# Attention scratch in DRAM: rows of keys and queries at a pitch of 5 KB instead of 4 KB

## The chip, the cores and the metric

The kernel runs on one NeuronCore of a Trainium2 chip. The metric is the device time of one execution in microseconds (us). Engines are named as in the profile: PE (TensorE matmul), PEld (its weight load), DVE (VectorE), ACT (ScalarE), POOL (GpSimd), SP (SyncE, which here only issues DMAs and waits).

## What is computed

Sixteen sequences of 256 rows and 256 columns go through four layers: a conditioned layer norm block, one of three routed MLPs, a transformer block with 16 heads and an external attention bias, and a rotation. Only the attention layer is touched. Cut to what matters:

```python
q = (x @ Wq + bq).reshape(B, S, N_HEAD, HEAD_DIM).transpose(0, 2, 1, 3)   # B=16, S=256, 16 heads of 16
k = (x @ Wk + bk).reshape(B, S, N_HEAD, HEAD_DIM).transpose(0, 2, 1, 3)
scores = jnp.einsum('bhqd,bhkd->bhqk', q / math.sqrt(HEAD_DIM), k)
scores = scores + attention_bias                 # (16, 16, 256, 256) float32
scores = jnp.where(src_mask, -jnp.inf, scores)
probs = jax.nn.softmax(scores, axis=-1)
ctx = jnp.einsum('bhqk,bhkd->bhqd', probs, v)
```

## The kernel before

The program runs its stages one after the other: the conditioning vectors, the first two layers (four sequences in flight), the attention of all 16 sequences (`attention`, lines 801 to 1346), and the feed-forward part with the rotation. Every engine has an instruction stream of its own, written out by hand, and they meet at semaphores.

**Precision.** Keys and queries are each split into a high and a low part (`k_part`, `q_part`, lines 832 and 833: 128 partitions x 2 parts x 2 chunks of 128 features x 256 positions, so 4 KB in each partition). A score is the sum of three products (high x high, high x low, low x high), and one matmul of 96 rows does all three: `k_stack` and `q_stack` hold three strips of 32 partitions (`K_TERMS`, `Q_TERMS`, line 811), one strip for each term, with two heads of 16 features in a strip. In `k_stack` the two heads of a pair lie in separate columns, with zeros in the other half of the strip.

**The way through DRAM.** To get from `k_part` (128 features over the partitions) to the strips, the values go through DRAM. Per sequence, SP issues:

- `write_keys` and `write_queries` (lines 936 and 940): one DMA of 512 KB each from `k_part` to `k_rows` and from `q_part` to `q_rows`, 128 rows of 4 KB.
- `stack_keys(m)` (line 947) for each chunk `m`: six DMAs of 64 KB, each 64 rows of 1 KB into 16 partitions of `k_stack`.
- `stack_queries(m)` (line 954): three DMAs of 128 KB, each 128 rows of 1 KB into 32 partitions of `q_stack`.

A row of 1 KB is 256 positions of one feature, one part and one chunk. In DRAM, one feature's 4 KB are the row of that feature in the scratch, so that rows which one such DMA reads lie 4 KB apart.

**Order on SP.** All DMAs of the attention stage are issued by SP into one queue, in the order of `loads` (lines 975 to 1002): the next sequence's x (`copy_x`, 256 KB), bias group 0 (`load_bias`, 1 MB as 1024 rows of 1 KB into 128 partitions), `write_keys`, `write_queries`, `stack_keys(0)`, bias group 1, `stack_queries(0)`, bias group 2, `stack_keys(1)`, `stack_queries(1)`, bias group 3. Ahead of them stand waits: `write_keys` waits for the low part of the keys, `stack_keys(0)` for the score matmuls that still read the first half of the stacks and for `k_out`, the landing of `k_rows`; `stack_queries(0)` for `q_out`.

**Order on PE.** `scores` (line 1087) runs 16 matmuls of 96 x 512 for a sequence, six slots ahead of their use. At the first and the ninth of them PE waits for `stacked[0]` and `stacked[1]`, the landings of the two halves. Between them stand the transposes of the probabilities (line 1100), the matmuls with the values (line 1114) and the projections of the next sequence (lines 379 to 381). POOL adds the mask to each bias group (line 1332), DVE adds the bias to the scores (line 1268), ACT takes the exponential (line 1182).

Of the kernel before, what the change touches and what calls it, by code (L numbers as in the profile page):

```python
# [13 lines left out]
F32 = mybir.dt.float32  # L14
# [9 lines left out]
P = 128  # L24
B = 16
S = 256
D = 256
TC = S // P
DC = D // P
# [6 lines left out]
HD = D // NH  # L36
# [38 lines left out]
def build_program(nc, a, out):  # L75

    with ExitStack() as whole:
# [32 lines left out]
        with ExitStack() as ctx:  # L110
            t["ff"] = sb("w_ff", [P, 2, DC * FF + FC * D], F32R, ctx)
            attention(nc, a, t, ps)
            feed_forward(nc, a, t, ps, out)
# [257 lines left out]
def wait_apart(eng, semaphore, count):  # L371

    eng.wait_ge(semaphore, count)
    eng.nop(nofuse=True)
# [426 lines left out]
def attention(nc, a, t, ps):  # L801
# [7 lines left out]
    STRIP = 2 * HD  # L809
# [13 lines left out]
    with ExitStack() as ctx:  # L823
        def sb(name, shape, dt=F32):
            return ctx.enter_context(nc.sbuf_tensor(name, shape, dt))

        def sem(name):
            return ctx.enter_context(nc.semaphore(name))
# [3 lines left out]
        q_part = sb("b_q", [P, 2, DC, S], F32R)  # L832
        k_part = sb("b_k", [P, 2, DC, S], F32R)
        q_stack = sb("b_q_stack", [TERMS * STRIP, NH // 2, S], F32R)
        k_stack = sb("b_k_stack", [TERMS * STRIP, NH // 2, 2, S], F32R)
        q_rows = nc.dram_tensor("q_rows", [P, 2, DC, S], F32, kind="Internal").ap()
        k_rows = nc.dram_tensor("k_rows", [P, 2, DC, S], F32, kind="Internal").ap()
        v_ones = [sb(f"b_v{l}", [P, TC, NH, VW]) for l in range(LANES)]
        bias = sb("b_bias", [P, GROUPS, GH, TC, S])
        mask8 = [sb(f"b_mask8{l}", [P, TC, S], U8) for l in range(LANES)]  # L840
# [20 lines left out]
        k_out, q_out = sem("b_k_out"), sem("b_q_out")  # L861
# [59 lines left out]
        @block.sync  # L921
        def _(sp):
            def load_bias(b, g):
                sp.dma_start(bias[:, g, :, :, :], a["fside_Bx16xSxS_0"][b, g * GH:(g + 1) * GH]
                             .rearrange("h (c p) k -> p h c k", p=P)).then_inc(bias_in[g], 16)

            def load_mask(b, l):
                sp.dma_start(mask8[l][:, :, :], a["mask"][b, 0].rearrange("(c p) k -> p c k", p=P)).then_inc(mask_in[l], 16)

            def copy_x(b):  # L930
                sp.dma_start(x_rows[:, :, :].rearrange("p (o c) d -> p o c d", o=1),
                             t["x3"][:, bass.ds(b, 1), :, :]).then_inc(x_in, 16)

            def write_keys(b):
                wait_apart(sp, q["k_lo"], b + 1)
                sp.dma_start(k_rows, k_part[:, :, :, :].bitcast(F32)).then_inc(k_out, 16)

            def write_queries(b):
                wait_apart(sp, q["q_lo"], b + 1)
                sp.dma_start(q_rows, q_part[:, :, :, :].bitcast(F32)).then_inc(q_out, 16)  # L940

            def stack_keys(m):
                for term, part in enumerate(K_TERMS):
                    for j in range(2):
                        lo = STRIP * term + HD * j
                        src = k_rows[:, part, m, :].rearrange("(n j d) s -> j d n s", j=2, d=HD)
                        sp.dma_start(k_stack[lo:lo + HD, IN_CHUNK * m:IN_CHUNK * (m + 1), j, :].bitcast(F32),
                                     src[j]).then_inc(stacked[m], 16)

            def stack_queries(m):  # L950
                for term, part in enumerate(Q_TERMS):
                    src = q_rows[:, part, m, :].rearrange("(n r) s -> r n s", r=STRIP)
                    lo = STRIP * term
                    sp.dma_start(q_stack[lo:lo + STRIP, IN_CHUNK * m:IN_CHUNK * (m + 1), :].bitcast(F32),
                                 src).then_inc(stacked[m], 16)

            copy_x(1)
            load_mask(0, 0)
            for g in range(2):
                load_bias(0, g)  # L960
            sp.wait_ge(once, LANES * 2 + 1)
            write_keys(0)
            write_queries(0)
            sp.wait_ge(k_out, 16)
            stack_keys(0)
            sp.wait_ge(q_out, 16)
            stack_queries(0)
            for g in range(2, GROUPS):
                load_bias(0, g)
            stack_keys(1)  # L970
            stack_queries(1)
            load_mask(1, 1)
            sp.dma_start(ff_raw[:, :], a["ff"][:, 0:FP]).then_inc(ff_in, 16)

            def loads(b, more=True):
                def next_bias(g):

                    wait_apart(sp, scored, 2 * FREE_SCORES + 2 * (UNITS * (b - 1)) + 2 * GU * (g + 1))
                    load_bias(b, g)

                if more:

                    wait_apart(sp, q["x_mm"], b + 1)
                    copy_x(b + 1)
                next_bias(0)

                wait_apart(sp, stacked[1], STACKED * b)
                write_keys(b)
                write_queries(b)

                wait_apart(sp, score_mm, UNITS * (b - 1) + UNITS // DC)
                wait_apart(sp, k_out, 16 * b + 16)
                stack_keys(0)
                next_bias(1)
                wait_apart(sp, q_out, 16 * b + 16)
                stack_queries(0)
                next_bias(2)

                wait_apart(sp, score_mm, UNITS * b)
                stack_keys(1)  # L1000
                stack_queries(1)
                next_bias(3)

            with sp.Fori(0, PAIRS - 1) as i:
                for l in range(LANES):
                    loads(LANES * i + (l + 1))

                    wait_apart(sp, q["mask"], LANES * i + (l + 1))
                    load_mask(LANES * i + (l + 2), l)

                wait_apart(sp, ff_lo, i + 1)
                sp.dma_start(ff_raw[:, :], a["ff"][:, bass.ds(FP * i + FP, FP)]).then_inc(ff_in, 16)
            loads(B - 1, more=False)
# [601 lines left out]
```

## Time and profile before

| | us |
|---|---|
| median of 3 runs (937.0 to 939.18) | 937.5 |
| the profiled execution: its own time | 934.42 |
| the profiled execution: its span, first to last instruction | 932.7 |
| PE busy in the span | 788.2 |
| DVE busy | 646.3 |
| ACT busy | 595.2 |
| POOL busy | 588.6 |

The span is cut into 40 slices of 23.3 us in the page's second part; the attention stage lies in slices 12 to 31, about 270 to 720 us. A DMA share is the mean busy share of 16 DMA engines, in which a packet that starts in a stretch counts with its whole time, so that it can stand a little above 1. A packet here is one row that a DMA moves.

### The profile page before, as it was taken

The page shows a single profiled execution, that of the slowest core. Times are in us where ns is not written, and L with a number is a line of the kernel's source. Part 1 is how long each engine was busy: PE and PEld are TensorE (multiplying, and loading weights), DVE is VectorE, ACT ScalarE, POOL GpSimd, SP SyncE. Part 2 cuts the span into 40 slices and gives each one's busy share as a digit, 9 for nine tenths or more (in the row PEclk, how much of TensorE's full clock was granted, in tenths as well). Part 3 has the DMA queues.
Part 4 walks back from the last instruction along what each step waited for, and adds up shares of the span by engine and source line. Part 5 has one row for each costly group of instructions (what it writes and reads, how often), then busy time and mean ns, then how long its engine had stood idle before and what let it go on. Part 6 is the DMA issues. An engine that isn't in the chain of part 4 may idle for free. (4 is left out here: it accounts for less than half of the span.)

```text
span 932.7 us, 20107 instructions
## 1 busy us (share of the span) xinstructions
PE 788.2 (85%) x5429; PEld 646.4 (69%) x5430; DVE 646.3 (69%) x2184; ACT 595.2 (64%) x1218; POOL 588.6 (63%) x464
## 2 busy tenths in 40 slices
PE   3679779788835788998989899899988599999996
PEld 2657667667634567776767777677765499999996
DVE  4357998998734678876878788787887555555542
ACT  2036555556315678886888888787878466666652
POOL 1124666666567677887788788787874155555553
PEclk9989989999968899998999999999999799999999
DMA  8600111100038988999999999999891000000000
GB/s 278 198 22 25 47 46 34 34 24 25 13 122 249 260 244 270 277 269 268 259 270 273 287 269 274 277 290 261 260 265 44 0 13 23 23 23 23 23 20 34
DMA packets 125760, 137.98 MB, mean 148 GB/s; under 512 B 12748, under 2 KB 115060, under 8 KB 125588
## 3 DMA queue, kind: packets, MB, share of 16 engines
q1 hardware_dynamic: 123668, 133.26, 48.3%
q10 hardware_dynamic: 1728, 3.15, 1.2%
q0 software_dynamic: 320, 1.05, 0.3%
q8 instruction: 20, 0.33, 0.2%
q14 instruction: 24, 0.20, 0.1%
HBM read 112.48 MB, written 21.00 MB: 143 GB/s over the span
## 5 line engine op out<-in xcount | busy, mean ns | idle before, releaser
L1332 POOL TENSOR_TENSOR b_bias<-b_bias,b_mask_sum 128x1024 f32<-128x1024 f32 x128 | 302.1, 2382 | 87.3 <-DMA b_bias<-in_fside_Bx16xSxS 84.2
L1182 ACT ACTIVATE b_prob<-b_prob,b_lowest 128x256 f32<-128x256 f32 x512 | 222.3, 502 | 8.7 <-DVE b_lowest L1268 8.7
L1268 DVE CUSTOM_DVE_ANT_0 b_prob<-ps,b_bias 128x256 f32<-128x256 f32 x512 | 190.5, 419 | 10.9 <-PE ps L1087 6.2
L1100 PE MATMUL ps<-ident,b_prob 128*128 128x128 f32 x1024 | 161.6, 281 | 15.1 <-ACT b_prob L1182 9.5
L1100 PEld LDWEIGHTS ps<-ident,b_prob 128*128 128x128 f32 x1024 | 127.8, 144 | 46.9 <-issue 15.2
L1087 PE MATMUL ps<-b_k_stack,b_q_stack 96*128 96x512 f32 x256 | 122.1, 479 | 34.6 <-DMA b_q_stack<-q_rows 28.7
L1189 ACT ACTIVATE b_pT<-ps 128x512 f32<-128x512 f32 x160 | 95.3, 596 | 61.4 <-PE ps L1100 58.8
L1276 DVE COPY b_pT<-ps 128x512 f32<-128x512 f32 x96 | 65.8, 686 | 30.5 <-PE ps L1100 30.3
L1087 PEld LDWEIGHTS ps<-b_k_stack,b_q_stack 96*128 96x128 f32 x256 | 50.2, 197 | 40.0 <-issue 27.2
L1498 DVE TENSOR_TENSOR c_act_part<-c_act,c_act_part 128x512 fp32r<-128x512 f32 x64 | 52.1, 828 | 31.1 <-ACT c_act_part L1461 31.1
L379 PE MATMUL ps<-w_ff,c_act_part 128*128 128x256 f32 x256 | 72.9, 285 | 0.0
L381 PE MATMUL ps<-w_ff,c_act_part 128*128 128x256 f32 x256 | 72.4, 283 | 0.0
L380 PE MATMUL ps<-w_ff,c_act_part 128*128 128x256 f32 x256 | 72.4, 283 | 0.0
L1114 PE MATMUL ps<-b_pT,b_v 128*32 128x256 f32 x1024 | 69.8, 391 | 0.6 <-DVE b_ctx L1288 0.6
L1531 POOL TENSOR_TENSOR x<-x,rows 128x512 f32 (+1 forms) x16 | 20.6, 1285 | 66.5 <-DVE c_norm L1482 66.5
L578 ACT ACTIVATE a_f<-a_v,shift,scale 128x256 f32<-128x256 f32 x64 | 34.9, 593 | 41.6 <-DVE a_v L701 41.4
L1458 ACT ACTIVATE c_act<-ps,vecs 128x512 f32<-128x512 f32 x64 | 44.2, 690 | 25.5 <-PE ps L381 25.2
L379 PE MATMUL ps<-c_h_part,w_ff 128*128 128x512 f32 x128 | 50.8, 397 | 2.6 <-DVE c_h_part L1489 2.6
L759 POOL TENSOR_TENSOR a_st<-a_st,halves 128x1 f32<-128x1 f32 x32 | 24.6, 768 | 44.2 <-DVE a_st L692 44.2
L380 PE MATMUL ps<-c_h_part,w_ff 128*128 128x512 f32 x128 | 50.5, 394 | 0.0
L381 PE MATMUL ps<-c_h_part,w_ff 128*128 128x512 f32 x128 | 50.3, 393 | 0.0
L380 PEld LDWEIGHTS ps<-w_ff,c_act_part 128*128 128x128 f32 x256 | 49.1, 192 | 0.3
(201 smaller groups left out, 1953.2 us busy)
## 6 DMA issues: line engine op xcount, KB each, us to landing
b_bias<-in_fside_Bx16xSxS SPq DMA_DIRECT2D x64, 1024.0 KB, 7.7
b_k_stack<-k_rows SPq DMA_DIRECT2D x192, 64.0 KB, 3.1
b_q_stack<-q_rows SPq DMA_DIRECT2D x96, 128.0 KB, 5.7
k_rows<-b_k SPq DMA_DIRECT2D x16, 512.0 KB, 5.8
q_rows<-b_q SPq DMA_DIRECT2D x16, 512.0 KB, 3.6
x_lane<-in_x SPq DMA_DIRECT2D x16, 256.0 KB, 2.7
out<-c_rot SPq DMA_DIRECT2D x16, 256.0 KB, 2.1
b_x_rows<-x SPq DMA_DIRECT2D x15, 256.0 KB, 6.1
```

The costliest lines, as they stand in the source:

```text
L379: pe.matmul(out, lhs[0], rhs[0], start=first, stop=False)
L380: pe.matmul(out, lhs[0], rhs[1], start=False, stop=False)
L381: return pe.matmul(out, lhs[1], rhs[0], start=False, stop=last)
L1087: pe.matmul(ps[:, S_BANK + x % 4, :], q_stack[:, pair, c * P:(c + 1) * P], k_stack[:, pair, :, :].rearrange("p j s -> p (j s)"), start=Tru ...
L1100: last = pe.transpose(ps[:, T_BANK + x % 2, j * P:(j + 1) * P], prob[:, x % NP_, j * P:(j + 1) * P], t["ident"][:, :])
L1114: last = pe.matmul(ps[VW * h:VW * (h + 1), V_BANK, 0:S], v_ones[l][:, kc, g * GH + h, :], pT[:, x // GU % 2, h, kc, :], start=(kc == 0), s ...
L1182: act.activation(prob[:, r, j * S:(j + 1) * S], prob[:, r, j * S:(j + 1) * S], ACT.Exp, bias=lowest[:, r, j:j + 1], scale=-1.0).then_inc(e ...
L1189: act.activation(pT[:, x // GU % 2, 2 * p:2 * p + 2, :, c * P:(c + 1) * P], ps[:, T_BANK + x % 2, :].rearrange("p (j c q) -> p j c q", j=2 ...
L1268: dve.tensor_tensor_reduce(prob[:, r, j * S:(j + 1) * S], ps[:, S_BANK + x % 4, j * S:(j + 1) * S], bias[:, g, 2 * p + j, c, :], -1.0, 3.0 ...
L1276: dve.tensor_copy(pT[:, x // GU % 2, 2 * p:2 * p + 2, :, c * P:(c + 1) * P], ps[:, T_BANK + x % 2, :].rearrange("p (j c q) -> p j c q", j= ...
L1332: pool.tensor_tensor(bias[:, g, :, c, :], bias[:, g, :, c, :], mask_sum[l][:, c:c + 1, :].to_broadcast([P, GH, S]), ALU.add).then_inc(bias ...
L1498: dve.tensor_tensor(a_part[:, 1, m, :], act_[:, m, :], a_part[:, 0, m, :].bitcast(F32), ALU.subtract).then_inc(ff_lo, 1)
```

## The change

The two DRAM scratch tensors get rows of 5 KB (five pieces of 256 float32) for each of the 128 partitions; the fifth piece is neither written nor read. The write DMAs address the first 4 KB of each row; the reads address the same pieces, now 5 KB apart. The number, order, sizes and waits of all instructions on all five engines are the same, and no byte more is moved: a DMA that wrote 128 rows of 4 KB one behind the other now writes them with 1 KB left out between them.

```diff
-        q_rows = nc.dram_tensor("q_rows", [P, 2, DC, S], F32, kind="Internal").ap()
-        k_rows = nc.dram_tensor("k_rows", [P, 2, DC, S], F32, kind="Internal").ap()
+        q_rows = nc.dram_tensor("q_rows", [P, 2 * DC + 1, S], F32, kind="Internal").ap()
+        k_rows = nc.dram_tensor("k_rows", [P, 2 * DC + 1, S], F32, kind="Internal").ap()
 ...
-                sp.dma_start(k_rows, k_part[:, :, :, :].bitcast(F32)).then_inc(k_out, 16)
+                sp.dma_start(k_rows[:, 0:2 * DC, :], k_part[:, :, :, :].rearrange("p h m s -> p (h m) s").bitcast(F32)).then_inc(k_out, 16)
 ...
-                sp.dma_start(q_rows, q_part[:, :, :, :].bitcast(F32)).then_inc(q_out, 16)
+                sp.dma_start(q_rows[:, 0:2 * DC, :], q_part[:, :, :, :].rearrange("p h m s -> p (h m) s").bitcast(F32)).then_inc(q_out, 16)
 ...
-                        src = k_rows[:, part, m, :].rearrange("(n j d) s -> j d n s", j=2, d=HD)
+                        src = k_rows[:, DC * part + m, :].rearrange("(n j d) s -> j d n s", j=2, d=HD)
 ...
-                    src = q_rows[:, part, m, :].rearrange("(n r) s -> r n s", r=STRIP)
+                    src = q_rows[:, DC * part + m, :].rearrange("(n r) s -> r n s", r=STRIP)
```

## Rows read from the trace of the kernel before

**Rows 1.** The page: span, DMA share in 40 slices, DMA issues with microseconds to landing.
```profile
span 932.7 us, 20107 instructions
...
DMA  8600111100038988999999999999891000000000
...
b_bias<-in_fside_Bx16xSxS SPq DMA_DIRECT2D x64, 1024.0 KB, 7.7
b_k_stack<-k_rows SPq DMA_DIRECT2D x192, 64.0 KB, 3.1
b_q_stack<-q_rows SPq DMA_DIRECT2D x96, 128.0 KB, 5.7
k_rows<-b_k SPq DMA_DIRECT2D x16, 512.0 KB, 5.8
q_rows<-b_q SPq DMA_DIRECT2D x16, 512.0 KB, 3.6
```

**Rows 2.** Busy time by stretch, three sequences in the middle of the attention stage.
```profile
core 0: us, PE busy (x) PEld busy (x) DVE busy (x) ACT busy (x) POOL busy (x), PEclk, DMA share, GB/s
...
480.00:507.00 27.00, 24.02 (x211) 18.76 (x209) 21.18 (x87) 22.12 (x52) 23.50 (x13) 1.00 0.95 275
507.00:534.00 27.00, 24.14 (x210) 18.68 (x208) 22.33 (x93) 23.67 (x56) 21.69 (x11) 1.00 0.95 279
534.00:560.00 26.00, 23.93 (x208) 18.71 (x208) 20.82 (x85) 21.69 (x52) 22.32 (x13) 1.00 0.96 277
```

**Rows 3.** Waits, 270 to 700 us: total, times, longest.
```profile
POOL b_bias L1332 <- DMA b_bias<-in_fside_Bx16xSxS: 83.1, 46, 5.6
...
PE ps L1087 <- DMA b_q_stack<-q_rows: 28.7, 14, 5.2
```

**Rows 4.** The timeline of PE: two first score matmuls of a sequence.
```profile
482.38 0.50 PE L1087 MATMUL ps<-b_k_stack,b_q_stack 96*128 96x512 f32 x1 [2.11 <-DMA b_q_stack<-q_rows]
...
507.82 0.50 PE L1087 MATMUL ps<-b_k_stack,b_q_stack 96*128 96x512 f32 x1 [0.62 <-DMA b_q_stack<-q_rows]
```

**Rows 5.** The timeline of SP, one sequence: issue start, duration, DMA.
```profile
488.70 0.38 SPq L924 DMA_DIRECT2D b_bias<-in_fside_Bx16xSxS  x1
491.53 0.35 SPq L936 DMA_DIRECT2D k_rows<-b_k  x1
495.28 0.35 SPq L940 DMA_DIRECT2D q_rows<-b_q  x1
497.03 2.67 SPq L947 DMA_DIRECT2D b_k_stack<-k_rows  x6
500.00 0.41 SPq L924 DMA_DIRECT2D b_bias<-in_fside_Bx16xSxS  x1
500.51 1.52 SPq L954 DMA_DIRECT2D b_q_stack<-q_rows  x3
502.38 0.41 SPq L924 DMA_DIRECT2D b_bias<-in_fside_Bx16xSxS  x1
506.63 2.66 SPq L947 DMA_DIRECT2D b_k_stack<-k_rows  x6
509.33 1.38 SPq L954 DMA_DIRECT2D b_q_stack<-q_rows  x3
511.02 0.40 SPq L924 DMA_DIRECT2D b_bias<-in_fside_Bx16xSxS  x1
```

**Rows 6.** Busy time by stretch: short stretches of that sequence; last columns DMA share, GB/s.
```profile
498.00:500.80 2.80, 2.80 (x29) 2.13 (x22) 2.49 (x9) 2.41 (x6) 2.50 (x3) 1.00 0.50 140
502.20:504.20 2.00, 2.00 (x24) 1.51 (x26) 2.00 (x7) 1.69 (x5) 2.00 (x1) 1.00 1.06 373
510.20:512.40 2.20, 2.20 (x27) 1.53 (x27) 2.03 (x11) 2.20 (x6) 1.84 (x2) 1.00 1.15 197
495.60:497.40 1.80, 1.30 (x9) 0.99 (x9) 1.76 (x8) 1.78 (x5) 1.63 (x2) 1.00 0.80 328
...
505.00:507.00 2.00, 2.00 (x19) 1.88 (x17) 0.87 (x3) 0.40 (x2) 1.49 (x2) 1.00 0.98 240
```

**Rows 7.** Waits of SP's queue, 290 to 700 us: total, times, longest.
```profile
SPq L374 <- PE ps L1087: 44.1, 14, 4.6
...
SPq L374 <- DMA k_rows<-b_k: 25.9, 12, 4.5
```

## The prediction

> **What bounds the kernel now.** I read the page first, then the busy time by stretch, then the waits, then SP's timeline. The page shows that the change can act only on slices 12 to 31, where the scratch is used, and that the DMA share is highest there of all the kernel [rows 1]. The stretches say how full each engine is: a sequence takes 26 to 27 us, of which PE is busy 24, ACT and POOL 21 to 24, DVE 21 to 22, and the DMA share is 0.95 [rows 2]. So PE and the DMA engines are both nearly full, and what a shorter transfer is worth is the time PE waits for one. That is small: PE waits for the stacks 28.7 us in 14 places, 2.05 us each [rows 3]. The places are the first score matmul of a sequence, for instance 2.11 us at 482.38 and 0.62 us at 507.82 [rows 4]. POOL's 83.1 us of waiting for bias groups [rows 3] cost by themselves nothing, since PE shows no wait for them.
>
> The chain to PE's wait is to be read in SP's timeline: the write of the keys is issued at 491.53; six key strips follow at 497.03, then a bias group at 500.00, and behind that the query strips at 500.51 [rows 5]. PE goes on at 507.82. SP waited for the landing of the key write 25.9 us in 12 places, and for the score matmuls 44.1 us in 14 [rows 7]; of the two it is the key write that holds the strips when PE is early. So two things of the change can move PE's wait: the time of the strip reads and that of the writes.
>
> **The change part by part.** *Instructions.* None is added, removed or moved, and no wait either: zero. SP's issue time of a strip is set by its count (six in 2.67 us [rows 5]), which stays.
>
> *The strip reads.* A sequence reads 12 x 64 KB and 6 x 128 KB, together 1.57 MB in rows of 1 KB. How slow are they? Three stretches of one sequence tell [rows 6], with the packet's time worked out as share x 16 engines x 1024 bytes / GB/s. From 502.20 to 504.20 a bias group alone is in the queue: 373 GB/s, 1.06 x 16 x 1024 / 373 = 47 ns for 1 KB. From 510.20 to 512.40, the second half's strips behind one another: 197 GB/s, 96 ns. From 498.00 to 500.80, the first half's key strips, each issued 0.44 us after the last, so that the queue runs empty between them: 140 GB/s at a share of 0.50, 59 ns. From 505.00 to 507.00, mostly the first half's query strips: 240 GB/s.
>
> So strips in a full queue run at half the speed of a bias group, with the same 1 KB rows. Two things differ between the two DMAs. One is the distance in DRAM between the rows that a DMA reads: 4 KB in the strips. The other is the destination: 16 or 32 partitions for a strip, 128 for a bias group. The change touches the first alone, so the question is which of them makes the 96 ns.
>
> Against the distance speak two rows. A bias group's own rows are not friendlier: by line 924 a partition's eight rows are 128 KB apart, thirty-two times 4 KB and a power of two as well, and its packets take 47 ns. And the key strips that run with gaps between them have the distance of 4 KB just the same, with 16 engines reading at once, and take 59 ns; the slowness comes when the queue is full, which is when many writes go to few partitions together. I therefore take the price of the 4 KB distance as zero, the row nearest to it being the bias group's 47 ns with rows at a distance that the change does not touch. The other end: all of the 96 ns above 47 is the distance, and the change takes it away.
>
> Two statements of the Trainium skill bear on this choice. "SBUF — State Buffer", section "Door 1: The DMA port swizzle", says that a DMA's speed follows from how many of the 16 ports into SBUF its partitions reach, that partitions 0 to 31 and 0 to 63 reach eight, and gives 189 and 196 GB/s for them against 328 for 128 partitions; the 197 GB/s of the strips [rows 6] agrees, and by that page the change brings nothing. "DMA: Bandwidth & Descriptors", section "Latency and other measured facts", says that copies slow down where the rows in HBM lie at a large power of two from each other, and that a few KB of padding restore them; its slow distances begin at 2 MiB, its list has 512 KiB as fast, and no run here shows either. Stretched to 4 KB it would be the first rival below.
>
> *The writes.* From 495.60 to 497.40 a query write moves 4 KB packets at 328 GB/s with a share of 0.80 [rows 6]: 0.80 x 16 x 4096 / 328 = 160 ns each, 128 / 16 = 8 for an engine, 1.28 us. Behind the change the destination has a hole of 1 KB after each 4 KB. No row shows such a write. The bound above: as if each KB had to be paid like a row of its own, 4 x 47 = 188 ns, so 8 x 28 = 0.22 us more for a write, 0.45 us for both. Below: a gain of the same size cannot be excluded, since rows spread over 640 KB may also meet less of the bias reads; I give it 0.2 us for both. I take zero, since the packet stays 4 KB and the 160 ns are already less than four rows of 1 KB. What covers it: the queries' write lands before its strips' turn comes behind the bias group; the keys' write has no cover, since SP waits for it.
>
> *Sum.* Zero + zero. The profiled execution, 934.42 us with a span of 932.7, would be repeated; it lies 3.1 us below the median of the timed runs, and as nothing is added I forecast the median, **937.5 us**. The runs of before spread by 0.23%, so some 2 us either way is what I allow this case: 935.6 to 939.4.
>
> **The rivals.** *The distance of 4 KB is what slows the strips.* Then in the second half 786 KB go at 373 instead of 197 GB/s, 2.11 instead of 3.99 us, and in the first half the query strips' 393 KB take 1.05 instead of 1.64 us; the first half's key strips are held by their issue. The query strips' 0.6 us act on PE's wait directly: 14 x 0.6 = 8.4 us, 929.1. The 1.9 us act as well as far as the queue stays full until the key write; both together, 2.5 us, are more than the mean wait of 2.05 us, so that all 28.7 us could go: 908.8 at most. Behind that PE's own 24 us a sequence are late next. For it: the 197 GB/s themselves, and that PE does wait for these strips. Against it: the 59 ns and the bias group's 128 KB. Chance 0.10 for the whole, between 909 and 929.
>
> *The distance is a part of it.* The strips' 59 ns with gaps against 47 ns leave 12 ns of 49 that the number of packets in the queue doesn't explain; if the distance makes those, a quarter of the above is won, 2 to 7 us: about 933, 930.5 to 935.5. Chance 0.14.
>
> *The holes slow the writes.* The mechanism: key write, `k_out`, SP's wait, key strips, bias group, query strips, PE's first score matmul. Each 0.1 us on the key write goes through to PE where SP waits for it, in 12 of 15 sequences. At the upper bound of 0.45 us a sequence for both writes, 15 x 0.45 = 6.8 us: 944. It decides the sign from 1.9 us on, 0.13 us a sequence, which is 16 ns more on each 4 KB packet of one write. For it: the destination is no longer one piece. Against it: packets keep their size, and the queries' write is covered. Chance 0.12, about 940.5, 939.5 to 944.
>
> *It doesn't do what it says.* If the rows of the scratch already lay apart in DRAM by another rule than their addresses, the time would be that of the forecast; it is counted there.
>
> **How the numbers follow.** No effect: 0.64, at 937.5 us. Faster 0.10 + 0.14 = 0.24; slower 0.12. About 0.2% (1.9 us) is what a measurement of this kernel can tell from no change. The range takes in the first case, the partial gain and half of the slow one: 930 to 941 us, which leaves out the whole gain (0.10) and the far half of the slow case (0.06).
>
> **What would show it.** If right: in the profile behind the change the second half's strips still run near 200 GB/s, the first half's key strips near 140; key strips land after about 3.1 us and query strips after 5.7, as now [rows 1]; PE's wait at line 1087 stays between 22 and 35 us. If the distance counts, the second half's strips go above 300 GB/s and that wait falls under 15 us. If the holes count, the 4 KB packets take 176 ns or more and SP's wait for the key write grows past 28 us. I'd be wrong above all if the narrow destination were only an attendant of the 197 GB/s: nothing in this trace reads widely spaced rows into few partitions, or closely spaced rows, so that the two are told apart by comparison alone.

## Result: 1% faster, where no effect was forecast

The changed kernel takes **928.35 us** (928.2 to 929.91, 4 runs) against 937.25 (936.15 to 939.18, 4 runs) for the kernel before: ratio 0.9897, 95% interval 0.9869 to 0.9924. Run again later beside the kernel before, it gave 931.59 against 938.73 us: 0.9933, 0.9908 to 0.9957. So the gain is real and lies between 7 and 9 us. The forecast was 937.5 us with 0.64 on no effect; 928.35 also lies 1.65 us below the range of 930 to 941.

The profile after the change is that of an execution of 929.91 us (before: 934.42). The page first, cut to the rows that answer to [rows 1]:

```profile
span 928.1 us, 20107 instructions
...
DMA  8600111100038898999999999999990000000000
...
b_bias<-in_fside_Bx16xSxS SPq DMA_DIRECT2D x64, 1024.0 KB, 7.5
b_k_stack<-k_rows SPq DMA_DIRECT2D x192, 64.0 KB, 3.1
b_q_stack<-q_rows SPq DMA_DIRECT2D x96, 128.0 KB, 5.8
k_rows<-b_k SPq DMA_DIRECT2D x16, 512.0 KB, 5.8
q_rows<-b_q SPq DMA_DIRECT2D x16, 512.0 KB, 3.3
```

Nothing here tells of a gain: instructions, sizes and the median times from issue to landing are those of before, the query strips' 5.8 us even 0.1 longer. The short stretches of one sequence answer to [rows 6]: the first half's key strips (495.00), then the second half's strips in a full queue (508.00).

```profile
core 0: us, PE busy (x) PEld busy (x) DVE busy (x) ACT busy (x) POOL busy (x), PEclk, DMA share, GB/s
...
495.00:498.20 3.20, 3.20 (x35) 2.26 (x32) 2.89 (x13) 2.82 (x7) 2.72 (x4) 1.00 0.45 133
508.00:511.00 3.00, 3.00 (x32) 1.90 (x31) 2.92 (x14) 2.85 (x7) 2.03 (x2) 1.00 1.17 194
```

133 and 194 GB/s where there were 140 and 197. So the large rival, in which the strips double their speed, is out at once. The waits (270 to 700 us) and two of PE's waits, which answer to [rows 3, 4]:

```profile
POOL b_bias L1332 <- DMA b_bias<-in_fside_Bx16xSxS: 79.1, 47, 6.0
...
PE ps L1087 <- DMA b_q_stack<-q_rows: 26.0, 15, 7.0
```

```profile
479.96 0.50 PE L1087 MATMUL ps<-b_k_stack,b_q_stack 96*128 96x512 f32 x1 [1.31 <-DMA b_q_stack<-q_rows]
506.50 0.50 PE L1087 MATMUL ps<-b_k_stack,b_q_stack 96*128 96x512 f32 x1 [1.72 <-DMA b_q_stack<-q_rows]
```

From 479.96 to 506.50 are 26.54 us, of which 1.72 is the wait: 24.82 us of PE's own time. In the kernel before, the next first score matmul after that of 507.82 came at 534.34:

```profile
534.34 0.50 PE L1087 MATMUL ps<-b_k_stack,b_q_stack 96*128 96x512 f32 x1 [1.71 <-DMA b_q_stack<-q_rows]
```

26.52 - 1.71 = 24.81. **A sequence takes 24.8 us plus PE's wait for the query strips**: worked out like this, 19 of the 22 sequences of the two profiles whose granted clock was 0.99 or more, which is practically the full 2.4 GHz, give 24.80 to 24.88 us. The wait is what the change can alter, and from 350 us on, behind the first sequences, it went from 19.2 us in 11 places

```profile
PE ps L1087 <- DMA b_q_stack<-q_rows: 19.2, 11, 2.8
```

to 15.8 us in 12:

```profile
PE ps L1087 <- DMA b_q_stack<-q_rows: 15.8, 12, 2.0
```

That is 3.4 us less, where the two spans differ by 4.6. But the wait is not all in which these two profiles differ. In the same stretch, before and after:

```profile
350.00:720.00 370.00, 337.13 (x2875) 261.02 (x2874) 291.60 (x1192) 308.65 (x724) 291.93 (x148) 0.98 0.89 259
350.00:720.00 370.00, 337.16 (x2927) 260.73 (x2926) 295.51 (x1205) 311.10 (x730) 293.15 (x149) 1.00 0.91 259
```

The mean granted clock was 0.98 before and 1.00 after, so a part of the kernel before ran at 1.2 GHz there. From the first score matmul of the fourth sequence to that of the last, 7.56 us were saved (320.94 and 313.38 us), of which only 2.2 are the wait and 5.4 PE's own time; outside this stretch the changed profile is the slower one. A second profile of the changed kernel (span 929.5 us) has the clock of the kernel before, 0.97 in both from 290 to 720 us. Its wait in the whole attention stage, against 28.7 us in [rows 3]:

```profile
PE ps L1087 <- DMA b_q_stack<-q_rows: 24.7, 12, 7.0
```

So at the same clock 4.0 us of waiting are gone, and the span is 3.2 us shorter. Nor does a higher clock go with a shorter time: three other executions of the changed kernel took 928.2 to 928.5 us with a mean clock of 0.937 to 0.941 over the span, less than the 0.960 of the profiled 929.91. The clock doesn't carry the gain.

### The profile page after: what moved, and what is told of

The parts are those of the page before. It is cut to its first block and busy times, and to the rows that moved or that the text cites. A ratio compares the mean times of both kernels' runs of the same rounds, so it can differ in the third digit from the quotient of the medians.

```text
span 928.1 us, 20107 instructions
## 1 busy us (share of the span) xinstructions
PE 785.3 (85%) x5429; PEld 644.3 (69%) x5430; DVE 646.2 (70%) x2184; ACT 594.4 (64%) x1218; POOL 588.2 (63%) x464
## 5 line engine op out<-in xcount | busy, mean ns | idle before, releaser
L1100 PE MATMUL ps<-ident,b_prob 128*128 128x128 f32 x1024 | 159.6, 279 | 14.8 <-ACT b_prob L1182 9.0
```

The source lines that it names most:

```text
L1100: last = pe.transpose(ps[:, T_BANK + x % 2, j * P:(j + 1) * P], prob[:, x % NP_, j * P:(j + 1) * P], t["ident"][:, :])
```

## Experiments

**1. The disputed cost by itself.** Groups of DMAs ahead of the attention stage, each behind the landing of the last, with rows 1, 4 and 5 KB apart into few and into all partitions, and writes with and without holes (the loops that issue them, cut):

```diff
+                at_4k = rows_1k.rearrange("(r f) k -> r f k", f=4)
+                at_5k = rows_1k[0:65535, :].rearrange("(r f) k -> r f k", f=5)
 ...
+                for view in (rows_1k, at_4k[:, 0, :], at_5k[:, 0, :]):
+                    narrow(view)
+                for view in (rows_1k, at_4k[:, 0, :], at_5k[:, 0, :]):
+                    wide(view)
+                writes(m4)
+                writes(m5)
```

> The kernel before, with eight groups of DMAs put ahead of the attention stage and a wait for all landings behind each: 12 DMAs of 256 KB in rows of 1 KB from the bias input into 32 partitions each (partitions 0 to 95 in turn, as the strips), with source rows 1 KB, 4 KB and 5 KB apart; 3 DMAs of 1 MB into 128 partitions, again 1, 4 and 5 KB apart; 6 writes of 512 KB in packets of 4 KB, rows 4 KB and then 5 KB apart. It takes some 100 us more than the kernel before, and only the eight groups are read. Narrow destination as the cause of the slow strips: about 200 GB/s in the first three groups alike, about 370 in the next three alike. Distance of 4 KB as the cause: 4 KB near 200 and 1 and 5 KB near 370, whatever the destination. Holes: the last two groups differ; without an effect both are near 390 GB/s.

Busy time by stretch, one stretch in each group, in that order (columns as above; last DMA share and GB/s):

```profile
272.00:284.00 12.00, 7.71 (x33) 6.83 (x32) 2.32 (x5) 2.96 (x5) 0.89 (x3) 0.50 1.12 206
289.00:301.00 12.00, 0.00 (x0) 0.00 (x0) 0.00 (x0) 0.00 (x0) 0.00 (x0) 0.50 1.12 206
306.00:318.00 12.00, 0.00 (x0) 0.00 (x0) 0.00 (x0) 0.00 (x0) 0.00 (x0) 0.50 1.12 209
322.50:330.00 7.50, 0.00 (x0) 0.00 (x0) 0.00 (x0) 0.00 (x0) 0.00 (x0) 0.50 1.06 351
333.50:341.00 7.50, 0.00 (x0) 0.00 (x0) 0.00 (x0) 0.00 (x0) 0.00 (x0) 0.50 1.09 357
345.00:352.50 7.50, 0.00 (x0) 0.00 (x0) 0.00 (x0) 0.00 (x0) 0.00 (x0) 0.50 1.10 357
355.00:362.00 7.00, 0.00 (x0) 0.00 (x0) 0.00 (x0) 0.00 (x0) 0.00 (x0) 0.50 1.02 405
364.00:371.00 7.00, 0.00 (x0) 0.00 (x0) 0.00 (x0) 0.00 (x0) 0.00 (x0) 0.50 1.02 404
```

Into 32 partitions 206, 206 and 209 GB/s; into 128 partitions 351, 357 and 357; writes 405 and 404. The two kinds of group also differ in the size of a DMA, 256 KB against 1 MB. That isn't what halves the speed: early in the kernel before, loads of 256 KB in rows of 1 KB into 128 partitions (of x and of a weight) ran at 349 GB/s:

```profile
24.00:26.00 2.00, 2.00 (x11) 2.00 (x11) 0.00 (x0) 0.00 (x0) 0.00 (x0) 1.00 1.10 349
```

So the narrow destination is the cause of the strips' half speed, the distance isn't, and holes cost a write nothing. That was the prediction's choice, and it is shown for these DMAs. But the kernel did get faster, so what is left is smaller than what this could tell, or not in rows read from another tensor.

**2. Which tensor, or the place.** Three kernels, each a part of the change: both scratch tensors a quarter longer with rows still 4 KB apart (if the two lie one behind the other in DRAM, which no trace tells, the keys' scratch then begins 128 KB later, as in the changed kernel); 5 KB for the keys alone; 5 KB for the queries alone.

```diff
-        q_rows = nc.dram_tensor("q_rows", [P, 2, DC, S], F32, kind="Internal").ap()
+        q_rows = nc.dram_tensor("q_rows", [P * 5 // 4, 2, DC, S], F32, kind="Internal").ap()[0:P]
```

> The kernel before with both scratch tensors a quarter longer (160 rows of 4 KB, of which 128 are used): size and place in DRAM as in the changed kernel, rows 4 KB apart as before. If place or size of the scratch makes the gain: ratio to the kernel before near 0.990. If the distance of the rows makes it: 1.000, within 0.002.

> Keys alone in rows of 5 KB, queries at 4 KB. If the gain comes from what PE waits for last, the query strips and their write: near 1.000. If each tensor's share of the DMA time counts: near 0.995. If the write of the keys, on which SP waits, makes it: near 0.990.

> Queries alone in rows of 5 KB, keys at 4 KB. If the gain comes from the query strips and their write: near 0.990. If each tensor's share counts: near 0.995. If the keys make it: near 1.000.

Ratios: **place** 0.9984 (0.9959 to 1.001), **keys5** 0.9994 (0.9968 to 1.002), **queries5** 0.9922 (0.9893 to 0.995). All of the gain is in the queries, and the keys' distance counts for nothing that can be told, nor do the longer tensors.

**3. Real strips, and reading apart from writing.** Groups with the query strips' own shape and order of parts, alone and between bias groups; and three kernels that write one pair of scratch tensors and read another, so that written and read distances can differ (the pair that is read is written for the first sequence alone):

```diff
-                        src = k_rows[:, part, m, :].rearrange("(n j d) s -> j d n s", j=2, d=HD)
+                        src = k_read[:, DC * part + m, :].rearrange("(n j d) s -> j d n s", j=2, d=HD)
 ...
-                    src = q_rows[:, part, m, :].rearrange("(n r) s -> r n s", r=STRIP)
+                    src = q_read[:, DC * part + m, :].rearrange("(n r) s -> r n s", r=STRIP)
```

> The kernel before, with groups of DMAs put ahead of the attention stage, a wait for all landings behind each; only the groups are read. They use the query strips' own shape (128 KB, 128 rows of 1 KB into 32 partitions, 4 rows each) and scratch tensors of their own, written once. First three groups, 24 strips one behind another: rows 4 KB apart with the real order of parts, in which two strips in a row read the same rows; rows 5 KB apart in the same order; rows 4 KB apart, each strip of a term from a scratch of its own, so that nothing is read twice in a row. Then six groups, 4 KB and 5 KB apart in turn: bias group, three strips, bias group, three strips, bias group. If reading rows at 4 KB twice in a row is slow: first group longer than the other two, by 10% or more. If the distance acts only where the strips stand between bias groups: first three alike at 200 GB/s, and the later groups at 5 KB shorter by some 0.8 us (0.4 us for each set of three). If neither: all alike within 0.2 us, and the gain must come from what the scratch's writes do.

24 strips in a row, a stretch in each of the first three groups (4 KB; 5 KB; 4 KB with nothing read twice in a row):

```profile
279.00:290.00 11.00, 1.63 (x12) 1.43 (x12) 1.57 (x3) 1.63 (x2) 0.00 (x0) 0.80 1.11 222
295.00:306.00 11.00, 0.00 (x0) 0.00 (x0) 0.00 (x0) 0.00 (x0) 0.00 (x0) 0.50 1.08 231
310.00:321.00 11.00, 0.00 (x0) 0.00 (x0) 0.00 (x0) 0.00 (x0) 0.00 (x0) 0.50 1.13 223
```

222, 231 and 223 GB/s: from first issue to last landing 16.17, 15.16 and 16.01 us, so 5 KB is 6% quicker and reading rows twice doesn't matter. Between bias groups, the third strip landed 2.05 to 2.35 us after the bias group ahead of it at 4 KB (mean of six 2.16) and 1.89 to 2.02 at 5 KB (1.94); the groups as a whole, 15.42 to 15.72 us, didn't differ by the distance.

> Keys and queries are written to one pair of scratch tensors each sequence as before, rows 4 KB apart, and the strips are read from a second pair with rows 4 KB apart, written for the first sequence alone, so that all sequences use the first one's keys and queries. The control for the next two. If it matters that the strips' rows were just written: near 0.990 against the kernel before. If only distances matter: near 1.000, within 0.003.

> As the control (strips read from a pair of scratch tensors that only the first sequence wrote), but the pair written each sequence has rows 5 KB apart; read rows 4 KB apart. If the holes in the writes make the gain: near 0.990. If the distance of the rows read makes it: near 1.000.

> As the control, but written rows 4 KB apart and read rows 5 KB apart. If the distance of the rows read makes the gain: near 0.990. If the writes make it: near 1.000.

Ratios 1.0162 (1.0132 to 1.0192), 1.0075 (1.0047 to 1.0103) and 1.0007 (0.9986 to 1.0029). This did not tell reading from writing: the control itself is 1.6% slower, of which the extra copies at the start explain little (PE's first score matmul comes at 292.3 us instead of 289.1), and both other kernels are faster than it. What I had not thought of is that a longer tensor for the writes may also move the one that is read, by 128 KB if they lie one behind the other. No trace shows that, but it led to the next.

**4. Distance or place of the queries' rows.** 24 strips from one 4 MB scratch, with start and distance varied; the kernel before with the queries' scratch 128 KB further on; the changed kernel with 8 KB; and the changed kernel with another order of strips.

```diff
-        q_rows = nc.dram_tensor("q_rows", [P, 2, DC, S], F32, kind="Internal").ap()
+        q_rows = nc.dram_tensor("q_rows", [P * 5 // 4, 2, DC, S], F32, kind="Internal").ap()[P // 4:P * 5 // 4]
```

> The kernel before, with groups of 24 query strips (128 KB, 32 partitions, real order of parts) ahead of the attention stage, each group behind the landing of the last, all read from one 4 MB scratch written before; only the groups' lengths are read. In order, start in KB and distance of rows in KB: 0 and 4; 0 and 5; 512 and 4; 640 and 4; 512 and 5; 1 and 4; 32 and 4; 0 and 4.25; 0 and 6; 0 and 8; 0 and 16; then 0 and 4, 0 and 5 once more. If a distance that is a power of two is slow: 4, 8 and 16 KB take 16 us or more at every start, and 4.25, 5 and 6 KB 15.2. If only the place of the rows counts, the groups at 4 KB differ among themselves by as much as 4 and 5 KB. If nothing does, and the 1 us found before was scatter, the repeats differ as much as the cases.

Length of each group, from the issue of its first strip to the landing of its last, in us:

| start KB, distance KB | us | start KB, distance KB | us |
|---|---|---|---|
| 0, 4 (twice) | 16.25, 16.21 | 0, 4.25 | 16.02 |
| 512, 4 | 15.72 | 0, 5 (twice) | 15.69, 15.58 |
| 640, 4 | 16.22 | 512, 5 | 15.68 |
| 1, 4 | 16.69 | 0, 6 | 15.21 |
| 32, 4 | 16.21 | 0, 8 | 15.88 |
| | | 0, 16 | 15.63 |

Repeats agree within 0.11 us. At 4 KB the start alone moves the time from 15.72 to 16.69; at 5 KB two starts agree. A power of two as such isn't slow (16 KB: 15.63).

> The kernel before with the queries' scratch 128 KB further on in DRAM (160 rows of 4 KB, the last 128 used); rows 4 KB apart. If the place of the queries' rows makes the gain: near 0.991. If their distance makes it: 1.000, within 0.003.

> The changed kernel with rows 8 KB apart instead of 5 KB. If any distance other than 4 KB will do, or the free room between the rows counts: near 0.990. If a distance that is a power of two is what costs: 1.000 or slower than the kernel before.

Ratios to the kernel before, run beside each: **qbase** 0.9929 (0.99 to 0.9959), **pitch8** 1.0087 (1.0059 to 1.0115). With rows 4 KB apart as before, moving the queries' rows by 128 KB brings what the change brings. The length of the tensor doesn't: **place** has the same length, uses the first rows and gave 0.9984. And 8 KB is slower than before. PE's wait for the query strips goes with it, qbase first, then pitch8:

```profile
PE ps L1087 <- DMA b_q_stack<-q_rows: 21.4, 11, 5.8
```

```profile
PE ps L1087 <- DMA b_q_stack<-q_rows: 38.9, 15, 6.8
```

The order of strips (the key strips change theirs likewise):

```diff
-                for term, part in enumerate(Q_TERMS):
+                for term, part in ((0, Q_TERMS[0]), (2, Q_TERMS[2]), (1, Q_TERMS[1])):
```

> The changed kernel with the strips of the three terms issued in the order first, third, second (keys: the two heads' strips alternating likewise), so that strips behind one another go to partitions of different halves (0 to 63, 64 to 127). If the narrow destination is what limits strips in a full queue, strips in both halves overlap, the second half's strips land 0.5 to 1 us sooner and the kernel is 5 to 10 us faster than the changed one, near 0.982 against the kernel before. If the order doesn't matter: near 0.990.

0.9942 (0.9918 to 0.9965), not to be told from the changed kernel. Strips behind one another in different halves of the partitions gain nothing here.

**5. More places and distances.** The changed kernel once more; with its queries' scratch 160 KB further on; the kernel before with the queries' scratch 256 KB further on; the changed kernel with rows 6 KB apart.

> The changed kernel once more, beside the kernel before on the same chip, since its ratio rests on four runs: 0.990, within 0.003, whatever the cause.

> The changed kernel with the queries' scratch 160 KB further on (160 rows of 5 KB, the last 128 used). If the distance of 5 KB makes the gain: near 0.990 as before. If the place of the rows makes it, and 5 KB only moved them: anywhere between 0.985 and 1.005, and apart from the changed kernel by more than 0.003.

> The kernel before with the queries' scratch 256 KB further on, rows 4 KB apart (128 KB gave 0.993). If any place other than the first is good, or the room ahead counts: near 0.993. If places differ one from another: not to be said ahead, 0.99 to 1.01, with PE's wait for the query strips (28.7 us before, 21.4 at 128 KB) going with the time.

> The changed kernel with rows 6 KB apart. In the groups of 24 strips ahead of the attention stage 6 KB was the fastest, 15.2 us against 15.6 at 5 KB and 16.2 at 4 KB. If what those groups show carries over: 0.985 or lower. If the place in the kernel's own scratch decides: not to be told from 5 KB, or slower.

Ratios: after2 0.9933 (0.9908 to 0.9957), shift5 0.992 (0.9889 to 0.9951), q256 **1.0075** (1.0053 to 1.0098), pitch6 0.9935 (0.9907 to 0.9962). PE's wait in q256:

```profile
PE ps L1087 <- DMA b_q_stack<-q_rows: 36.3, 16, 3.4
```

With rows 4 KB apart three places gave 1.000, 0.993 and 1.0075; 5 KB at two places and 6 KB at one gave 0.9897 to 0.9935. So the gain is not the price of 4 KB taken away; 5 KB is one of the arrangements that do well, and of those tried, the three with 5 or 6 KB all did.

The arrangements of the queries' rows side by side. The fourth column is worked out for each profile: from the landing of bias group 1 to that of the third query strip behind it, mean of sequences 2 to 14; the fifth to the landing of bias group 2, behind the strips.

| kernel | queries' rows | ratio to before | strips, us | strips and bias group, us |
|---|---|---|---|---|
| queries5 | 5 KB | 0.9922 | 1.61 | 5.20 |
| changed (two profiles) | 5 KB | 0.9897, 0.9933 | 1.74, 1.68 | 5.33, 5.19 |
| qbase | 4 KB, +128 KB | 0.9929 | 1.70 | 5.25 |
| pitch6 | 6 KB | 0.9935 | 1.77 | 5.42 |
| shift5 | 5 KB, +160 KB | 0.992 | 1.80 | 5.42 |
| place | 4 KB | 0.9984 | 1.95 | 5.55 |
| before | 4 KB | 1 | 1.99 | 5.51 |
| keys5 | 4 KB | 0.9994 | 2.12 | 5.72 |
| q256 | 4 KB, +256 KB | 1.0075 | 2.17 | 5.79 |
| pitch8 | 8 KB | 1.0087 | 2.23 | 6.09 |

The strips' time goes with the ratio: 1.6 to 1.8 us in the kernels that are faster, 1.95 to 2.12 in those that take as long as before, 2.17 and 2.23 in the slower ones. Profiles with the same queries' rows differ by up to 0.17 us (5 KB: 1.61 to 1.74; 4 KB: 1.95 to 2.12). So 5 KB and 4 KB at the first place are clearly apart, while the 2.17 of q256 can't be told from the 2.12. The order of strips above has 1.80 at 0.9942, which fits; the three kernels of experiment 3 have 2.29, 1.92 and 1.90 us at 1.0162, 1.0075 and 1.0007, so the second of them is slower than its strips say. It is a relation between kernels, then, and not the whole of their time.

From before to the changed kernel the strips' time is 0.25 to 0.31 us less in each of 15 sequences, 3.8 to 4.7 us, and what follows in the queue lands sooner by about as much. The spans of these profiles differ by 4.6 and 3.2 us, so that for the profiled executions this is the size of the gain. It is about half of the 7 to 9 us between the medians: the profiled execution of the kernel before, 934.42 us, lies 3 to 4 us below its medians. What makes the rest these profiles can't show.

**6. The wait taken away by order.** The first half's query strips ahead of bias group 1, at 4 KB and at 5 KB:

```diff
                 stack_keys(0)
-                next_bias(1)
                 wait_apart(sp, q_out, 16 * b + 16)
                 stack_queries(0)
+                next_bias(1)
                 next_bias(2)
```

> The kernel before with the query strips of the first half issued ahead of bias group 1 instead of behind it; rows 4 KB apart, same place. If PE's wait for those strips is what the time follows: the wait falls from 28.7 us to under 10, ratio near 0.98. If the loop is held by the total of the DMA work: the wait moves elsewhere (to the strips of the second half, or to the bias), ratio 0.995 to 1.005.

> The same order with rows 5 KB apart. If the gain of 5 KB is only the earlier landing of the strips that PE waits for: nothing is left of it, the same ratio as with rows 4 KB apart within 0.003. If it is DMA work saved: lower than that by 0.007.

Both are slower: 1.0142 (1.0121 to 1.0163) and 1.0113 (1.0087 to 1.014). The order gave the strips a short way (three in 3.8 us from issue instead of 7.5) and lost more in front of it. SP's waits, 290 to 700 us, in qfirst4, against 25.9 us in 12 places in [rows 7]:

```profile
SPq L374 <- DMA k_rows<-b_k: 85.4, 14, 7.3
```

The key write now stands behind more of the bias in the queue and lands 7.9 us after its issue (median) instead of 5.8; the key strips start later, and PE waits for the query strips more than ever:

```profile
PE ps L1087 <- DMA b_q_stack<-q_rows: 49.5, 26, 3.1
```

At 5 KB that is 38.8 us in 25 places. The pair differs by 0.003, which was to be expected if the gain is only an earlier landing, but the intervals overlap: it doesn't settle whether anything of the gain is DMA time saved as such. What it shows is that the order in this queue matters more than the distance: moving one bias group back by one place costs 13 us.

## Why the prediction was wrong

- *What bounds the kernel*: right. A sequence is PE's 24.8 us and its wait for the query strips, and the kernels that moved the time most moved that wait: 21.4 us in qbase, 36.3 in q256, 38.9 in pitch8, against 28.7. A single profile doesn't always show it: shift5, with a ratio of 0.992, has 28.0 us in an execution of 933.84, its slowest.
- *Instructions, and the writes at zero*: right. 405 and 404 GB/s without and with holes; the slow rival with the holes has no ground.
- *The narrow destination as the cause of 197 GB/s*: right, 206 to 209 GB/s at three distances into 32 partitions, 351 to 357 into 128. What this settles is the near doubling between 197 and 373, not the last 10%. In the Trainium skill, "SBUF — State Buffer", section "Door 1: The DMA port swizzle", lists 189 GB/s for partitions 0 to 31 and 328 for all 128; the traces agree.
- **The failed step** is the sentence behind it: "I therefore take the price of the 4 KB distance as zero". It went from "not the cause of most of it" to "no cause of any of it", and so the term of the strip reads stood at zero. The query strips of the first half took 1.99 us behind the bias group before and 1.68 to 1.74 after, 13% to 16% less; over 15 sequences that is 3.8 to 4.7 us where the sum has nothing. The sentence also takes the distance as the only thing that the change alters for a read. The place of the rows changes with it, and by qbase the place alone brings as much. My two rows against the distance, 47 ns for the bias group's packets and 59 ns for key strips with gaps, were about other DMAs: the key strips indeed gained nothing (keys5 0.9994).
- The rival "the distance is a part of it", 933 us with a chance of 0.14, comes nearest: its 2 to 7 us end where the measured gain of 7 to 9 begins. The cause that it names isn't shown: at 4 KB qbase gains as much and q256 loses, and at 8 KB pitch8 loses.
- *Signs in the profile*: all that I named for "no effect" came true (strips at 194 GB/s, key strips at 133, landings after 3.1 and 5.8 us, a wait of 26.0 us, inside my 22 to 35), while the time fell by 1%. The bands were as wide as the effect: 13 us of wait are 1.4% of the time.

**What stays open:** what about the place of the queries' rows sets the strips' speed. The traces here tell neither which addresses a tensor got nor which of the memory's parts serve them, and groups that run alone don't rank the arrangements as the kernel does (8 KB: 15.88 us, less than 4 KB at the same start, but slower in the kernel). What the runs show at these distances is a few per cent that depends on the place. In the Trainium skill, "DMA: Bandwidth & Descriptors", section "Latency and other measured facts", tells of slow copies at distances of 2 MiB and more and calls the cause an inference; no run here reads at such distances.

## What to carry to other kernels

In a loop in which one engine and the DMA queue are both nearly full, a transfer that ends a wait can be worth its difference once for each pass: here 0.3 us on 2 us, in 15 sequences, are 0.5% of the kernel. "Not the main cause" must not be booked as zero there. Where a DRAM scratch is read back in rows, try its place and its row distance as one would a tile size, and try the place alone as a control: the gain of a padded row may be only that of another place. Before moving a transfer forward, look at what it pushes back in the same queue.

## What the runs showed of the hardware

- DMAs with rows of 1 KB into 32 partitions ran at 206 to 209 GB/s, into 128 partitions at 351 to 357, at source distances of 1, 4 and 5 KB alike.
- The start of the rows alone moved a group of 24 query strips (128 KB each) from 15.72 to 16.69 us at a distance of 4 KB, with repeats within 0.11 us, and the whole kernel from 0.993 to 1.0075 of its time before.
- The kernel's time scattered from 932.7 to 943.3 us over 24 runs beside the first experiments, far more than the 937.0 to 939.18 of the first three; with 12 runs of a kernel (place) against these 24 the interval of the ratio is 0.26% to either side, so a difference of 0.3% takes some ten runs of each here.
